# Score products in eight 64x32 tiles and value products in four 128x32 tiles

**Trace summary.** The page is one execution under the profiler, slowest core; times in us unless marked ns, Lnnn a source line. Parts: engine busy times, 40 slices in busy tenths (PEclk is TensorE's granted clock), DMA queues, the critical chain, the costliest instruction groups (busy, mean ns, idle before and its releaser), DMA issues.

```text
span 3183.8 us, 66940 instructions; the slowest of 8 cores (3179.4 to 3183.8 us)
## 1 busy us (share of the span) xinstructions
PE 3089.9 (97%) x23805; PEld 1272.8 (40%) x23805; DVE 2090.2 (66%) x2517; ACT 1863.1 (59%) x2762; POOL 262.6 (8%) x249
## 2 busy tenths in 40 slices
PE   4999989999999999999999999999899999999998
PEld 2444433333333333333333333333344444444444
DVE  5555467777777777777787788777554435444453
ACT  3466558888888888888888766667322212122221
POOL 3010000000000000000000042000200000000000
PEclk8999999999999999999999999999999999999999
DMA  5587611221222122121121210121211010000100
GB/s 147 167 270 264 221 51 48 74 68 52 71 74 71 45 75 74 48 94 49 60 89 41 75 40 8 21 88 35 86 38 38 21 40 20 28 33 21 40 8 20
DMA packets 75521, 223.96 MB, mean 70 GB/s; under 512 B 34752, under 2 KB 34880, under 8 KB 69824
## 3 DMA queue, kind: packets, MB, share of 16 engines
q1 hardware_dynamic: 63040, 177.73, 18.3%
q0 software_dynamic: 12160, 41.95, 3.7%
HBM read 177.31 MB, written 42.07 MB: 69 GB/s over the span
## 4 chain that ended last, share of the span: by engine, by line
PE 93%; DVE 2%; issue 2%; ACT 1%; DMA 1%; SPq 0%; DVEq 0%; ACTq 0%; POOL 0%; POOLq 0%
PE av L571 23%; PE ps L559 22%; PE ph L537 11%; PE psm L595 9%; PE pf_g L657 7%; PE pf_d L690 7%; PE pf_u L665 7%; PE pf_d L624 5%; PE pm L504 1%; ACT f_gT L811 1%; DVE wlo L941 1%; PE pm L498 1%; DMA msks<-msk 1%; PE pth L473 0%; PE ptl L476 0%
## 5 line engine op out<-in xcount | busy, mean ns | idle before, releaser
L941 DVE TENSOR_TENSOR wlo<-w 128x1024 bf16<-128x1024 f32 x1024 | 1254.2, 1261 | 388.6 <-ACT w L754 381.5
L754 ACT ACTIVATE w<-ps,cb 128x512 f32<-128x512 f32 x2048 | 1240.0, 689 | 400.1 <-PE ps L559 398.0
L559 PE MATMUL ps<-qq,hb 64*128 64x512 bf16 x6144 | 754.8, 379 | 1.5 <-ACT w L754 1.5
L571 PE MATMUL av<-w,vv 128*64 128x512 bf16 x4096 | 565.2, 396 | 0.0
L798 ACT ACTIVATE f_sg<-pf_g,f_sc 128x512 f32<-128x512 f32 x128 | 87.9, 687 | 599.3 <-PE pf_g L657 599.2
L559 PEld LDWEIGHTS ps<-qq,hb 64*128 64x128 bf16 x6144 | 258.3, 94 | 448.1 <-issue 199.1
L595 PE MATMUL psm<-w,onesb 128*32 128x512 bf16 x2048 | 327.7, 398 | 0.4 <-DVE sums L946 0.4
L571 PEld LDWEIGHTS av<-w,vv 128*64 128x64 bf16 x4096 | 185.5, 108 | 339.2 <-issue 217.9
L571 PE MATMUL av<-wlo,vv 128*64 128x512 bf16 x2048 | 309.1, 378 | 5.9 <-DVE wlo L941 5.6
L595 PE MATMUL psm<-wlo,onesb 128*32 128x512 bf16 x2048 | 313.5, 385 | 0.0
L657 PE MATMUL pf_g<-f_wg,f_xT 128*128 128x512 fp8e4 x1024 | 243.6, 381 | 1.4 <-ACT f_xT L787 1.4
(11 more groups left out here) (135 smaller groups left out, 2413.2 us busy)
## 6 DMA issues: line engine op xcount, KB each, us to landing
raw<-wgT SPq DMA_DIRECT2D x16, 2048.0 KB, 11.1
raw<-wuT SPq DMA_DIRECT2D x16, 2048.0 KB, 11.2
raw<-wdT SPq DMA_DIRECT2D x16, 2048.0 KB, 11.8
xa<-x_full SPq DMA_DIRECT2D x32, 512.0 KB, 12.0
h_d<-hst POOLq DMA_DIRECT2D x48, 256.0 KB, 8.4
hb<-h_d SPq DMA_DIRECT2D x6, 2048.0 KB, 10.0
rbc<-rc_d SPq DMA_DIRECT2D x64, 128.0 KB, 4.7
at_d<-ahl POOLq DMA_DIRECT2D x32, 256.0 KB, 2.8
```

What stands on the lines that cost most here:

```text
L559: mm = te.matmul(ps[2 * (it % 2) + hx][:], h[64 * hx:64 * hx + 64, hl, rc * 128:(rc + 1) * 128], q[64 * hx:64 * hx + 64, ql, sc * 512:(sc ...
L571: te.matmul(av[n % 2][64 * hx:64 * hx + 64, :], v[:, vl, rc, 64 * hx:64 * hx + 64], w[hx], start=(first and rc == 0), stop=(last and rc == ...
L754: ac.activation(w32[:, it % 4, 512 * hx:512 * (hx + 1)], ps[2 * (it % 2) + hx][:], AFT.Exp, bias=cb[:, p % 2, 2 * sc + hx:2 * sc + hx + 1] ...
L941: v.tensor_tensor(wlo[:, k, :], w32[:, k, :], w16[:, k, 1::2], ALU.subtract).then_inc(v_wl, 1)
```

**Starting point.**

| | before |
|---|---|
| time, median of 3 runs | 3290.97 us (3184.46 to 3678.63) |
| the profiled execution's own time | 3185.37 us |
| its span on the slowest core | 3183.8 us |
| TensorE matmul busy | 3089.9 us (97%), 23805 matmuls |
| TensorE weight load busy | 1272.8 us (40%), 23805 loads |
| VectorE busy | 2090.2 us (66%) |
| ScalarE busy | 1863.1 us (59%) |
| score matmuls (L559) | 6144, 754.8 us busy, mean 379 ns |
| value matmuls (L571) from the high part | 4096, 565.2 us busy, mean 396 ns |
| value matmuls (L571) from the low part | 2048, 309.1 us busy, mean 378 ns |
| sum matmuls (L595) | 4096, 641.2 us busy, means 398 and 385 ns |
| instruction fetch, both queues | 4.28 MB |

**Reference program.**

```python
h = jnp.einsum('bse,end->bsnd', x, proj_weight)        # x after layernorm
q = jnp.einsum('bsnd,ndh->bsnh', h, attn_weight)
scores = jnp.einsum('bsnh,brnh->bsnr', q, h) / head_dim
w = jax.nn.softmax(scores, axis=-1)
v = jnp.einsum('brnd,ndh->brnh', h, value_weight)
attn_out = jnp.einsum('bsnr,brnh->bsnh', w, v)
...
x = x + attn_out.reshape(b, s, -1) @ out_w.T + out_b
x = x + ffn(layernorm(x))
```

**Patch.** The score products are cut into four matmuls of 32 keys each, so that a tile of the array is 64 rows by 32 columns and eight tiles lie side by side; 12 score matmuls of a batch become 48. The value products are cut into four tiles of 128 rows by 32 columns where they were two of 64 columns; 12 of a batch become 24. The sums, which had four tiles of 32 columns, are not touched. Each matmul comes with a weight load of its own, and all of them stream 512 columns as before.

```diff
             h, q = hb[:, p % 2], qq[p % 2]
             for j, (hl, ql) in enumerate(((0, 0), (0, 1), (1, 0))):
-                for hx in range(2):
-                    mm = te.matmul(ps[2 * (it % 2) + hx][:],
-                                   h[64 * hx:64 * hx + 64, hl, rc * 128:(rc + 1) * 128],
-                                   q[64 * hx:64 * hx + 64, ql, sc * 512:(sc + 1) * 512],
-                                   start=(j == 0), stop=(j == 2), tile_position=(64 * hx, 0))
-                    if j == 2:
-                        mm.then_inc(t_s, 1)
+                for g in range(4):
+                    for hx in range(2):
+                        k0 = rc * 128 + 32 * g
+                        mm = te.matmul(ps[2 * (it % 2) + hx][32 * g:32 * g + 32, :],
+                                       h[64 * hx:64 * hx + 64, hl, k0:k0 + 32],
+                                       q[64 * hx:64 * hx + 64, ql, sc * 512:(sc + 1) * 512],
+                                       start=(j == 0), stop=(j == 2),
+                                       tile_position=(64 * hx, 32 * g))
+                        if j == 2 and g == 3:
+                            mm.then_inc(t_s, 1)
...
             n, rc, v = it // 32, it % 32, vv[(it // 128) % 2]
-            for hx in range(2):
-                te.matmul(av[n % 2][64 * hx:64 * hx + 64, :], v[:, vl, rc, 64 * hx:64 * hx + 64],
-                          w[hx], start=(first and rc == 0), stop=(last and rc == 31),
-                          tile_position=(0, 64 * hx))
+
+            for g in range(4):
+                te.matmul(av[n % 2][32 * g:32 * g + 32, :], v[:, vl, rc, 32 * g:32 * g + 32],
+                          w[g // 2], start=(first and rc == 0), stop=(last and rc == 31),
+                          tile_position=(0, 32 * g))
```

**Effect.** New time over old: 1.0075, so slower.

The kernel became slightly slower: the ratio to the kernel before is 1.0075, with a 95% interval of 1.0057 to 1.0093. The runs at full clock are 3206.78 and 3212.63 us after, against 3184.46, 3185.81 and 3186.68 us before.

The account below looks back on a forecast made before the run. The prediction took TensorE to bound the attention, with streamed columns per slot unchanged. It summed 3185 - 46 + 6 to about 3145 us, with a range of 3075 to 3275 us.

Parts of the forecast that it names:

- What bounds the kernel: In the attention, TensorE was taken to set the pace: busy for 399.75 us in a stretch of 400 us.
- The change of shape that goes: Between value products and sums, one change of tile shape per batch goes: about 0.09 us in 512 batches, or 46 us.
- The 48 more pairs of weight load and matmul in a batch: In each attention batch, the added pairs were taken to be hidden, with a few us lost at the starts (6 us).
- The rival that was named: In the scores, TensorE can't issue a pair every 27 ns: kernel about 3850 us; chance of slower 0.28.

**Why the prediction was wrong.**

**The time.** The forecast was 3145 us, 1.3% faster, from 46 us won and 6 us lost. The measured ratio is 1.0075, with 3206.78 and 3212.63 us against 3184.46 to 3186.68 us: inside the range that was given, but on the other side. That it lies inside is luck, since a gain of 53 us and a loss of 78 us nearly cancel.

**What bounds the kernel: right.** TensorE sets the pace of the attention. Its regular batch went from 3.44 to 3.34 us, and its value products waited hardly longer for VectorE than before (7.5 us in all on one core, against 6.3).

**The change of shape that goes: right, and a little undersized.** The forecast gave about 0.09 us to the change from value tiles to the different tiles of the sums, 46 us in 512 batches. The value products' median went from 1.469 to 1.346 us, or 63 us in all. From the start of the low value products to the sums it was 0.52 us and is 0.43 us; most of the rest lies in the high ones before them (0.94 to 0.92 us). With the value products alone in four tiles of 32 columns the kernel took 3138 us, a ratio of 0.9818, so the gain is theirs. The Trainium skill's page "TensorEngine Tiling (Array Packing)", section "Tiling Modes", says that a change of the tiling mode drains TensorE. The trace agrees, with 0.09 us for it here.

**The 48 more pairs of weight load and matmul in a batch: this step failed.** They were taken to be hidden, with 6 us lost, and no reason was given. In the regular batch they nearly are: the scores' median went from 1.399 to 1.419 us, 10 us in all. But every pair is also two instructions to be fetched, and nothing was counted for that. TensorE's queue fetched 394 blocks of 16 KB where it had fetched 202, and a block of the attention lasted 5.2 us instead of 12.3. Every weight chunk and every pair of heads brings a load of 2 MB that takes about 10 us to land, and around each of them two neighbouring blocks lie 7.0 to 12.2 us apart. TensorE then ran dry: in 31 waits it stood still until 1.26 to 1.62 us after the next block had landed. On one core (core 2), the time that the attention's groups of scores, value products and sums took beyond the median of their kind went from 15.1 to 93.4 us. **That is the main cause: stalls for instructions behind data loads. They are most of the 78 us lost there (56 us in groups that such a wait interrupts or ends, and 7.5 more in groups at half clock), against 53 us that the tiles won.** With the loads cut into pieces of 256 and 512 KB, the same tiles took 3168 us, a ratio of 0.9926, and the idle time in such waits fell from 41 to 48 us on a core to 6.6 to 19.8 us. The same cut loads on the old tiles changed nothing (0.9988, 0.9955 to 1.0021).

**The rival that was named: not what happened.** It said that TensorE can't issue a pair every 27 ns, since a job's pairs came every 56 ns, which would have cost hundreds of us. The 48 pairs of a regular score group came in 1.42 us, or 30 ns each. The loss came from the supply of instructions and not from issuing them, and the profile of before held the sign of it: 4.28 MB of instructions, most of them TensorE's, a number that was listed and not used.

**The two parts do not add up, and that points to the cause.** With the value products alone cut smaller the kernel won 1.8%, with the scores alone it lost 0.6%; with both it lost 0.75%. Each part alone still leaves a block that lasts 9.2 or 6.3 us, and little idle time (at most 3.0 and 9.5 us on a core). Both together leave 5.2 us, and 41 to 48 us. That the step is so steep fits the stock that TensorE had in hand when it ran dry, between one and two blocks (256 to 460 instructions on core 2). By that, as an estimate, TensorE can go on for at most 18 us with the value products alone, 13 us with the scores alone and 10 us with both, and a load takes 10 to 11 us. The scores' eight tiles bring no gain of their own: their six slots of 512 columns stay six, and a change of shape stays on either side of them.

**What stays open.** Why a block is late behind the load was not settled: whether its fetch is asked for late or waits its turn can't be told from records that begin when a packet moves. The Trainium skill's page "Runtime: NRT & Kernel Launch", section "Instruction fetch mechanics", says that blocks of 16 KB are fetched ahead into a buffer of 128 KiB for TensorE, and calls the cost mostly hidden. The size of a block agrees (394 packets, 6.46 MB). The trace shows less in hand than such a buffer holds, at most 460 instructions or 29 KB in the stalls of core 2. That the fetch is hidden does not hold here: with one block at 1202.86 us and the next at 1212.55 us, TensorE had nothing left to issue until 1.36 us after that one had landed. Nor was a kernel run in which all loads are cut and spread. Where the loads were cut, the pieces of h were still issued within 2 to 3 us and the gate and up weights were not cut, and most of the 13 stalls that were left on one core lie near these loads. How much of the loss would go with them is open. So are two of the 13, before which less than 0.02 MB of data had passed between two blocks, and the part of the 78 us that lies outside the stalls.

**What to carry to other kernels.**

When a matmul is cut into more and smaller tiles, count the instructions as well as the columns. A block held 256 instructions here (192 blocks more for 49152 instructions more); divide that by the new rate, and compare the time of one to two blocks with the longest data load that runs beside it. One block alone is not the measure: at 9.2 us, less than a load of 10 to 11 us, almost nothing was lost, while at 5.2 us, where two blocks are as long as a load, it was 41 to 48 us. Where the load is as long, look for waits that end by "issue" in the middle of a group, and cut the load into pieces with gaps, or keep only that part of the change that wins. Here that part is to give neighbouring groups of matmuls the same tile shape.

**What the runs showed of the hardware that was not expected.**

A long wait can cost more than its own length, since the granted clock was halved after some of them. This is the table by stretches, core 2 after, around the longest one without a releaser (the last three numbers are the granted clock, the DMA share and GB/s):

```profile
1612.00:1613.90 1.90, 1.90 (x59) 0.61 (x48) 1.90 (x2) 0.97 (x2) 0.00 (x0) 1.00 0.77 142
1613.90:1617.70 3.80, 0.00 (x0) 0.00 (x0) 2.84 (x3) 3.08 (x5) 0.00 (x0) 1.00 0.81 317
1617.70:1621.10 3.40, 2.75 (x28) 1.09 (x32) 0.15 (x1) 0.00 (x0) 2.15 (x3) 0.50 0.06 23
1621.10:1640.00 18.90, 18.58 (x429) 7.59 (x430) 14.08 (x15) 13.95 (x22) 0.41 (x1) 1.00 0.06 17
```

TensorE did nothing from 1613.9 us on, with the DMA engines 81% busy; it began again at 1618.35 us, and from 1617.7 to 1621.1 us it was granted 0.50, the 1.2 GHz level, before it had 2.4 GHz again. Four such stretches of 3.4 us lie in core 2's attention after 430 us, three around such stalls and one after a wait of 1.9 us for ScalarE, and none before the change. At half speed each gives up about 1.7 us, together some 7 of the 78 us by which the excess grew.

In a steady run eight tiles of 64 by 32 took 30 ns for a pair of weight load and matmul, which is no more than 1.4% above the two tiles of 64 by 128 in time (1.419 against 1.399 us for the same columns).
